# Two-layer graph attention: layer 2's source scores through DRAM and GpSimd, W2's column sums on ScalarE, the mean subtracted on two engines in turn

## The edit

Layer 2's source scores now go the way of layer 1's. GpSimd copies the four columns of a group into `cols2` (16 bytes in each partition), a DMA writes them to DRAM, a second DMA reads them back broadcast to 128 partitions (`arow2`, 256 KB), and GpSimd adds row and mask for each graph (`zpre2`), which ScalarE reads from SBUF. The bfloat16 split, its transposition, the copy of the rows and the two score matmuls are gone for the first 60 graphs. For the last four graphs VectorE makes a diagonal matrix of the column, and TensorE adds the mask and the product of ones with that diagonal (in float32) in PSUM; the first graph's layer 1 row is made in the same way. The sums over W2's products are made by ScalarE with an accumulating copy (eight instructions) in place of two VectorE reductions. The mean is subtracted by ScalarE for even graphs and by GpSimd for odd ones; before, ScalarE did it for all. The blocks of every loop body stand in another order and at other step offsets. The diff, cut to its core:

```diff
-        cols2_res = sb("cols2_res", [128, 4])
-        cols2_part = sb("cols2_part", [128, 2, 128], bf16)
-        rows2 = sb("rows2", [128, 2, N], bf16)
+        cols2 = sb("cols2", [128, 2, G])
+        arow2 = sb("arow2", [128, 2, G * N])
+        zpre2 = sb("zpre2", [128, 2, N])
...
+        a2_scr = nc.dram_tensor("a2_scr", [NG, N, G], fp32, kind="Internal").ap()
...
-        FIRST, LAST = -5, 100
+        FIRST, LAST = -25, 71
...
+                    g = (t + 3) // G
+                    wait(sp, "cols2_ready", g + 1)
+                    sp.dma_start(a2_scr[g], cols2[:, g % 2]).then_inc(S[f"col2_out{g % 2}"], 16)
...
+                    wait(sp, f"col2_out{g % 2}", 16 * (g // 2 + 1))
+                    wait(sp, "zpre2_ready", G * (g - 1))
+                    sp.dma_start(arow2[:, g % 2], a2_scr[g].rearrange("s a -> (s a)").partition_broadcast(128))\
+                      .then_inc(S[f"row2_in{g % 2}"], 16)
...
-                    w2_low()
-                if t == 12:
-                    w2_products()
-                b = t - 20
+                if t % G == 2 and group((t - 2) // G) and (t - 2) // G < NG - 1:
+                    g = (t - 2) // G
+                    wait(pool, "xl2_ready", G * (g + 1))
+                    wait(pool, f"col2_out{g % 2}", 16 * (g // 2))
+                    pool.tensor_copy(cols2[:, g % 2], xl2[:, g % 3, :, DO]).then_inc(S["cols2_ready"], 1)
...
                         .then_inc(S["h1T_lo_ready"], 1)
-                if t == 11:
+                b = t - 4
+                if graph(b) and b < NB - G:
+                    g, c = b // G, b % G
+                    q = b % 2
+                    wait(pool, f"row2_in{g % 2}", 16 * (g // 2 + 1))
+                    wait(pool, f"maskT_in{g % 2}", 16 * (g // 2 + 1))
+                    wait(pool, "z2_ready", b - 1)
+                    pool.tensor_tensor(zpre2[:, q], arow2[:, g % 2].rearrange("p (s a) -> p a s", a=G)[:, c], maskT[:, g % MS, c], ALU.add)\
+                        .then_inc(S["zpre2_ready"], 1)
...
-                    wait(pool, "xl2_ready", G * (g + 1))
-                    wait(pool, "rows2_done", g - 1)
-                    split(xl2[:, g % 3, :, DO], cols2_res[:, :], [cols2_part[:, g % 2, NP * p:NP * p + 4] for p in range(3)],
-                          3 * g, "cols2_step", "cols2_ready")
...
+                if graph(b) and b % 2 == 1:
+                    g, c = b // G, b % G
+                    q = b % 2
+                    wait(pool, "mv_ready", b + 1)
+                    wait(pool, "hT_done", b - 1)
+                    pool.tensor_scalar(hn[:, q], xs[:, b * D:(b + 1) * D], mean_var[:, g % 3, c, 0:1], None,
+                                       ALU.subtract).then_inc(S["hn_ready1"], 1)
...
         @block.scalar
         def _(act):
+            def w2_column(side):
+                act.wait_ge(S["w2_prod"], side + 1)
+                for h in range(H):
+                    last = act.activation(w2_prod[side][:, h], w2_prod[side][:, h], ACT.Copy,
+                                          accum_out=w2[:, h, DO + side:DO + side + 1])
+                last.then_inc(S["w2_att"], 1)
...
+                b = t - 4
+                if graph(b):
+                    g, c = b // G, b % G
+                    q = b % 2
+                    wait(act, "zpre2_ready", min(b + 1, NB - G))
+                    wait(act, "e2_ready", b - 1)
+                    wait(act, "top2_ready", b - 1)
+                    if b >= NB - G:
+                        act.wait_ge(S[f"score2_done{c}"], 1)
+                    act.activation(z2[:, q], zpre2[:, q] if b < NB - G else p_xl[:, q, 0:128], ACT.Prelu,
+                                   bias=xl2[:, g % 3, c, DO + 1:DO + 2], alpha=SLOPE).then_inc(S["z2_ready"], 1)
+                if t == -10:
+                    w2_column(1)
...
+                b = t + 15
+                if graph(b) and b % 2 == 0:
+                    g, c = b // G, b % G
+                    q = b % 2
+                    wait(act, "nm_ready", b // 2 + 1)
+                    wait(act, "hT_done", b - 1)
+                    act.activation(hn[:, q], xs[:, b * D:(b + 1) * D], ACT.Identity, bias=neg_mean[:, g % 3, c:c + 1])\
+                       .then_inc(S["hn_ready0"], 1)
...
+                b = t + 9
+                if graph(b):
+                    q = b % 2
+                    if b == 0:
+                        act.wait_ge(S["sum0_ready"], 1)
                     wait(act, "xl1_ready", b + 1)
-                    wait(act, "zpre_ready", b + 1)
+                    wait(act, "zpre_ready", b)
...
-                    mm.then_inc(S["xl2_done"], 1)
-                if t % G == 2 and group((t - 22) // G):
-                    g = (t - 22) // G
-                    wait(pe, "cols2_ready", g + 1)
-                    nc.tensor.transpose(p_rows2, cols2_part[:, g % 2], ident_bf[:, :]).then_inc(S["rows2_done"], 1)
...
+                                             start=(h == 0 and n == 0), stop=False)
+                if t == 61:
+                    pe.wait_ge(S["diag2_ready0"], 1)
+                    wait(pe, "xl0_ready", NB)
+                    nc.tensor.matmul(p_xl[:, 0, 0:128], ident_bf[:, :], maskT[:, (NG - 1) % MS, G - 4, :], start=True, stop=False)
+                    nc.tensor.matmul(p_xl[:, 0, 0:128], ones[:, :], hn[:, 0, 0:128], start=False, stop=True)\
+                      .then_inc(S["score2_done0"], 1)
...
-                if graph(b):
-                    g, c = b // G, b % G
-                    q = b % 2
-                    if b == 0:
-                        pe.wait_ge(S["b2_ready"], 1)
-                    wait(pe, "e2T_ready", b - 1)
-                    wait(pe, "rows2_ready", g + 1)
-                    wait(pe, f"maskT_in{g % 2}", 16 * (g // 2 + 1))
-                    if b == 0:
-                        wait(pe, "rows2_ready", 1)
-                    nc.tensor.matmul(p_o2[:, q, 0:128], ident_bf[:, :], maskT[:, g % MS, c, :], start=True, stop=False)
-                    nc.tensor.matmul(p_o2[:, q, 0:128], pick[:, c, :], rows2[:, g % 2], start=False, stop=True)\
-                      .then_inc(S["score2_done"], 1)
...
+                    w1_attention()
+                b = t + 15
+                if graph(b):
+                    q = b % 2
+                    wait(pe, f"hn_ready{b % 2}", b // 2 + 1)
                     wait(pe, "hT_lo_ready", b)
...
+                    nc.tensor.matmul(p_o2[:, q, 256:512], e2T[:, q], xl2[:, g % 3, c, 0:DO], start=True, stop=True)\
+                      .then_inc(S["o2_done"], 1)
+                if t == -11:
+                    pe.wait_ge(S["diag0_ready"], 1)
+                    pe.wait_ge(S["const_ready"], 2)
+                    nc.tensor.matmul(p_turn[:, :], ones[:, :], zpre[:, 1], start=True, stop=True).then_inc(S["row0_done"], 1)
...
+                    wait(dve, "hT_done", NB)
+                    dve.tensor_scalar(hn[:, 1, 0:128], ident[:, :], xl2[:, (NG - 1) % 3, G - 3, DO:DO + 1], None, ALU.mult)\
+                       .then_inc(S["diag2_ready1"], 1)
+                if t == -10:
+                    dve.wait_ge(S["row0_done"], 1)
+                    dve.wait_ge(S["maskT_in0"], 16)
+                    dve.tensor_tensor(slots(zpre[:, 0]), slots(p_turn[:, :]),
+                                      maskT[:, 0, 0].unsqueeze(1).to_broadcast([128, 4, 128]), ALU.add).then_inc(S["sum0_ready"], 1)
```

More of the change, by code:

```diff
@@ L102, in preln_gat_residual_kernel @@
         w1T = z
-        w2_prod = [tile[:].rearrange("p a (b f) -> p (a b) f", b=2) for tile in (prob, probT)]
+        w2_prod = [tile[:].rearrange("p a (b f) -> p (a b) f", b=2) for tile in (elu_exp, h1T)]
         p_hT = pb("p_hT", [128, 512])
@@ L175, in body @@
                         load_adj(g)
-                b = t - 20
-                if graph(b):
[L178 to L189, removed]
+                if t % G == 1 and group((t + 3) // G) and (t + 3) // G < NG - 1:
+                    g = (t + 3) // G
+                    wait(sp, f"col2_out{g % 2}", 16 * (g // 2 + 1))
+                    wait(sp, "zpre2_ready", G * (g - 1))
+                    sp.dma_start(arow2[:, g % 2], a2_scr[g].rearrange("s a -> (s a)").partition_broadcast(128))\
+                      .then_inc(S[f"row2_in{g % 2}"], 16)
             for c in range(KC):
@@ L262, in layernorm_scale @@
                     .then_inc(S["rstd_ready"], 1)
[L264 to L271, removed]
-            def body(t):
-                b = t - 18
-                if graph(b):
-                    q = b % 2
-                    if b == 0:
[L278 to L284, removed]
+            def body(t):
+                b = t + 8
+                if graph(b) and b > 0:
                     g, c = b // G, b % G
                     q = b % 2
-                    wait(pool, f"arow_in{b % 4}", 16 * (b // 4 + 1))
+                    if b == 1:
+                        pool.wait_ge(S["row0_done"], 1)
```

(127 more changed lines are left out.)

405 lines of the change are left out of this document (189 added, 216 removed).

## What the kernel has to compute

```python
h = jnp.maximum(_layernorm(x, axis=-1), 0.0)             # x: (64, 128, 256)
mask = (adj > 0) | jnp.eye(N, dtype=bool)[None]          # adj: (64, 128, 128)

def gat_layer(x, mask, W, a_src, a_dst, bias, concat):
    B, N, _ = x.shape
    H, F = a_src.shape
    xl = (x @ W).reshape(B, N, H, F)
    asrc = jnp.einsum('bnhf,hf->bnh', xl, a_src)
    adst = jnp.einsum('bnhf,hf->bnh', xl, a_dst)
    e = jax.nn.leaky_relu(asrc[:, :, None, :] + adst[:, None, :, :], 0.2)
    e = jnp.where(mask[..., None], e, -1000000000.0)
    attn = jax.nn.softmax(e, axis=1)
    out = jnp.einsum('bsdh,bshf->bdhf', attn, xl)
    out = out.reshape(B, N, H * F) if concat else out.mean(axis=2)
    return out + bias

h = jax.nn.elu(gat_layer(h, mask, W1, att_src1, att_dst1, b1, concat=True))   # 4 heads of 128
h = gat_layer(h, mask, W2, att_src2, att_dst2, b2, concat=False)              # 1 head of 256
return x + h
```

## Where the time went without the edit

| what | value |
|---|---|
| time, median of 3 runs (lowest to highest) | 371.5 us (369.56 to 372.72) |
| the profiled execution, its own time | 369.68 us |
| the profiled execution, its span | 367.9 us |
| busy over the span: PE, PEld | 347.6 us (94%), 330.5 us (90%) |
| busy over the span: ACT, DVE, POOL | 331.1 us (90%), 320.6 us (87%), 278.7 us (76%) |
| from 0 to 50 us: PE, ACT, DVE, POOL busy | 37.16, 33.98, 35.76, 34.12 us |
| DMA share of 16 engines from 200 to 250 us | 0.46 |
| granted TensorE clock | full speed in all stretches but the last 8 us |
| last product of W2 with a low part ends, last result written by DVE | about 354 us, about 366 us |

### One profiled run, no edit

How to read it: one execution, slowest core, us unless ns; L and a number is a source line. 1 busy time by engine, 2 the same in 40 slices (tenths; PEclk the granted TensorE clock), 3 DMA queues, 4 the chain that set the end, 5 groups by cost and what they waited for, 6 DMA issues and landing times.

```text
span 367.9 us, 10667 instructions
## 1 busy us (share of the span) xinstructions
PE 347.6 (94%) x2801; PEld 330.5 (90%) x2801; DVE 320.6 (87%) x987; ACT 331.1 (90%) x1237; POOL 278.7 (76%) x307
## 2 busy tenths in 40 slices
PE   3868899999999999999999999999999999999984
PEld 3857799999999999999999999999999999997952
DVE  3588899899999989899999989999998988887765
ACT  3449999999999999999999999999999999999652
POOL 5467999997878777787878787787878788787620
PEclk9999999999999999999999999999999999999999
DMA  6677554545354554546354454435344243330112
GB/s 195 215 160 157 138 110 111 113 91 111 104 144 117 148 111 118 133 99 127 108 144 117 141 115 124 130 94 137 103 88 113 88 110 70 103 101 31 43 60 86
DMA packets 55114, 42.37 MB, mean 115 GB/s; under 512 B 20616, under 2 KB 46864, under 8 KB 55056
## 3 DMA queue, kind: packets, MB, share of 16 engines
q1 hardware_dynamic: 55040, 41.70, 44.2%
q10 hardware_dynamic: 16, 0.00, 0.0%
HBM read 31.07 MB, written 8.52 MB: 108 GB/s over the span
## 4 chain that ended last, share of the span: by engine, by line
POOL 45%; issue 28%; PE 14%; ACT 5%; DVE 4%; DMA 2%; POOLq 1%; SPq 0%; DVEq 0%; ACTq 0%
POOL h1T_lo L303 17%; POOL prob L281 13%; POOL zpre L290 8%; POOL rstd L261 4%; ACT e L356 2%; PE p_xl L501 2%; PE p_o L462 2%; PE p_o L477 1%; ACT z L408 1%; PE p_xl L553 1%; DMA maskT<-neg_mask 1%; PE p_xl L449 1%; DVE result L713 1%; PE p_xl L432 1%; PE p_hT L541 1%
## 5 line engine op out<-in xcount | busy, mean ns | idle before, releaser
L281 POOL TENSOR_TENSOR prob<-e,rden 128x512 f32<-128x512 f32 x64 | 66.7, 1042 | 49.9 <-DVE rden L707 48.7
L356 ACT ACTIVATE e<-z,minus_top 128x128 f32<-128x128 f32 x256 | 100.4, 413 | 0.0
L290 POOL TENSOR_TENSOR zpre<-arow,maskT 128x512 f32<-128x512 f32 x64 | 91.6, 1431 | 3.6 <-DMA maskT<-neg_mask 2.8
L303 POOL TENSOR_TENSOR h1T_lo<-h1T,h1T_hi 128x512 fp32r<-128x512 f32 x64 | 82.3, 1286 | 5.9 <-DVE h1T L588 5.9
L408 ACT ACTIVATE z<-zpre,xl 128x128 f32<-128x128 f32 x256 | 83.1, 419 | 0.7 <-POOL zpre L290 0.7
L462 PE MATMUL p_o<-probT,xl 128*128 128x128 f32 x512 | 68.7, 277 | 2.1 <-DVE h1T L588 2.1
L501 PE MATMUL p_xl<-w_hi,h1T_hi 128*128 128x258 f32 x256 | 69.3, 303 | 0.0
L462 PEld LDWEIGHTS p_o<-probT,xl 128*128 128x128 f32 x512 | 62.6, 192 | 3.0 <-issue 1.9
L501 PE MATMUL p_xl<-w_lo,h1T_hi 128*128 128x258 f32 x256 | 63.6, 281 | 0.0
L356 ACT ACTIVATION_READ_ACCUMULATOR e<-z,minus_top 128x1 f32 x256 | 54.7, 214 | 0.0
L501 PEld LDWEIGHTS p_xl<-w_hi,h1T_hi 128*128 128x128 f32 x256 | 48.6, 190 | 0.4 <-issue 0.4
(11 more groups left out here) (89 smaller groups left out, 927.0 us busy)
## 6 DMA issues: line engine op xcount, KB each, us to landing
arow<-a_scr SPq DMA_DIRECT2D x64, 256.0 KB, 3.9
out_dram<-result SPq DMA_DIRECT2D x64, 128.0 KB, 3.1
xs<-in_x_dram SPq DMA_DIRECT2D x15, 512.0 KB, 5.4
adj_raw<-in_adj_dram SPq DMA_DIRECT2D x16, 256.0 KB, 4.4
a_scr<-xl SPq DMA_DIRECT2D x64, 2.0 KB, 2.1
arow<-in_L_gnn_W_dram SPq DMA_DIRECT2D x2, 256.0 KB, 3.3
w<-in_L_gnn_W_dram SPq DMA_DIRECT2D x1, 512.0 KB, 7.2
xs<-in_x_dram SPq DMA_DIRECT2D x1, 384.0 KB, 5.6
```

What stands on the lines that cost most here:

```text
L281: pool.tensor_tensor(slots(prob[:, q]), slots(e[:, q]), rden[:, q].unsqueeze(2).to_broadcast([128, 4, 128]), ALU.mult)\
L290: pool.tensor_tensor(slots(zpre[:, q]), arow[:, b % 4].rearrange("p (s a) -> p a s", a=4), maskT[:, g % MS, c].unsqueeze(1).to_broadcast([ ...
L303: pool.tensor_tensor(h1T_lo[:, q], h1T[:, q], h1T_hi[:, q].bitcast(fp32), ALU.subtract)\
L356: last = act.activation(e[:, q, its], z[:, q, its], ACT.Exp, bias=minus_top[:, q, a:a + 1], accum_out=den[:, q, a:a + 1])
```

## Expected

The prediction took TensorE to bound the period: about 5.15 us per graph falls to 4.95, so 60 graphs give back up to 12 us, less 3 us for waits: 371.5 - 9 gives 362.5 us, range 354 to 371.

## Timing with the edit

The edit hardly moved the run time (+0.5%).

The changed kernel takes 372.62 us (median of 20 runs, 370.94 to 375.22), the kernel before 370.56 us in the same series (20 runs, 369.26 to 372.72). The ratio is 1.005, with a 95% interval from 1.003 to 1.0071: slower by half a per cent. The profiled execution spans 372.5 us, where that of before spans 367.9 us.

A forecast was written before the change was run, and what follows sets the result against it.

The forecast's parts named there:

- TensorE bounds the period, and two score matmuls less save about 0.2 us per graph: TensorE in the main loop: without two bfloat16 matmuls and a transposition, about 0.2 us per graph goes, period 5.15 to 4.95.
- ScalarE loses about 0.3 us per graph and no longer ties: ScalarE in the loop: half the mean's subtraction (525 ns every second graph) and the row copy go, some 0.3 us per graph.
- VectorE stays near 4.8 us: VectorE in the loop: its work per graph was to stay near 4.8 us.
- GpSimd goes from 4.15 to 4.7 us per graph plus gaps: GpSimd in the loop: adds about 0.36 us, and 0.5 every second graph, drops the split (about 0.2): 4.15 to 4.7 us.
- 3 us off for waits passed on: GpSimd, in order and nearly full, passes some waits on, so 3 us come off the gain of up to 12 us.
- The start and the end taken as even: Before and after the loop: TensorE's first row, ScalarE's eight sums and float32 score matmuls at the end, no net change.
- The strongest way to the other side: GpSimd's new work ahead of h1T_lo or prob becomes the bound: 5.25 us per graph, 377.5 us; slower by over 1%: 0.12.

The follow-up runs named there:

- the first four experiments: Changed kernel with one-input mask (368.05 us), mask at its old place (361.14), mean all on ScalarE (362.67); kernel before with mask at the new place (372.53).

## Looking back

### Why the prediction was wrong

**The main cause.** The change was to shorten the period, and it does; a wait that the reordered kernel brought in took it all back. VectorE's mask instruction, once per four graphs, makes from the adjacency the values that are added where there is no edge. It reads two tensors from SBUF, and beside most of GpSimd's large instructions it does not start until one of them has ended, often only where GpSimd pauses. It took a median of 0.68 us before and of 2.44 us after, up to 4.02 us. The sixteen of them add up to 33.0 us where 10.9 would do. With only the source of its second input changed to PSUM (and a wait for the product that stands there), at the same place in VectorE's order and with GpSimd busy for 99% of the time, the mask took 0.68 us every time and the kernel 358.8 us instead of 372.6. So the wait costs 13.8 us, 3.7% of the time. The Trainium skill, page "SBUF — State Buffer", section "SBUF: two separate sides", states the rule: VectorE and GpSimd share one pair of ports to SBUF, which an instruction of VectorE with two SBUF inputs (against one of GpSimd that reads SBUF), or in a two-port mode, takes for its whole length, and the other engine is shut out meanwhile. The traces agree for most of GpSimd's instructions: 0.68 us with one input in PSUM, up to 4.02 us with both in SBUF. They do not for GpSimd's subtraction of the mean, which reads SBUF too: with the mask one place earlier it ran beside that in eleven groups, took 0.68 us, and neither was held up. There the measurement decides.

**TensorE bounds the period, and two score matmuls less save about 0.2 us per graph: right in size.** With the wait gone, a group of four takes 19.9 us in place of 20.7, that is 4.98 us per graph in place of 5.18; the forecast was 4.95. TensorE has no idle time then, but ScalarE and GpSimd are busy for 99%, so which of the three sets the 4.98 us was not separated.

**ScalarE loses about 0.3 us per graph and no longer ties: not borne out.** ScalarE was busy for 48.4 of 50 us at 5.18 us per graph before, and for 49.4 of 50 at 4.98 with the mask's wait gone: 5.02 and 4.92 us per graph, a fall of 0.1 us, and a share that rose. The forecast had half of the mean's 525 ns and the copy of the rows in it; why the busy time fell by less was not followed up. What it did lose counts. With the mean put back on ScalarE for all graphs it was busy for all of 200 to 250 us, and a group of four took about 20.07 us in place of 19.92.

**"VectorE stays near 4.8 us": this step failed.** VectorE's busy time rose from 4.85 to 5.14 us per graph (49.5 of 50 us from 200 to 250 us), and with the mask's wait gone it was 4.82. The forecast was summed from the durations in the kernel before, where the mask takes 0.68 us, and a duration was taken for a property of the instruction. It was a property of the place. In the kernel before the mask stood just ahead of the reciprocal for which GpSimd's softmax product (prob) waits, so that GpSimd was idle while it ran (from 203.78 to 204.92 us, with the mask at 204.07). The change moved it behind the instruction that makes layer 2's input (h1T), where GpSimd goes from the sum of row and mask of layer 1 (zpre, 1.43 us) to the low part of h1T (h1T_lo, 1.3 us) to the new sum for layer 2 (0.5 us). That every loop body was reordered was known, and the forecast did not ask what would stand beside what.

**GpSimd goes from 4.15 to 4.7 us per graph plus gaps: right in kind, mis-sized in two terms.** The terms that were forecast, 0.36 us, half of 0.5 us, and 0.2 us off, add up to 4.56 and not to 4.7. The mean's subtraction measured 0.946 us, not 0.5, and layer 2's sum of row and mask 0.506 us, not 0.36; with these the same sum gives 4.93. With the mask's wait gone, GpSimd is busy for 99% of the time at 4.98 us per graph, which is 4.93. That alone would have cost nothing, as 358.8 us shows. Its harm was indirect: it closed the pauses in which the mask used to run. With the mean put back on ScalarE for all graphs, GpSimd had pauses again, the mask took a median of 0.684 us and the kernel 362.7 us.

**Place and load act together.** With the mask moved back to its old place, and all else as changed, the kernel took 361.1 us. With the mask at the new place in the kernel before, whose GpSimd idles for a fifth of the time, it took a median of 1.57 us and the kernel 372.5 us, against 370.5: a group of four still took 20.75 us, as VectorE had slack. Either alone costs about 2 us (372.5 against 370.5, and 361.1 against the 358.8 without any wait), and both together 13.8.

**"3 us off for waits passed on": the second step that failed.** The forecast did allow that GpSimd, nearly full, would hold others up, and put 3 us on it. The one such wait that the runs isolate, the mask's, cost 13.8 us.

**The start and the end taken as even: off by about 2 us.** With the mask's wait gone, the profiled execution is 11.0 us shorter than that of the kernel before. It takes 3.4 us longer to the first graph's product with W2, 13.2 us less from there to the last graph's, and 1.2 us less behind it. So the graphs gave back 13 us where 12 were forecast, and the start took 3 of them, which the forecast had booked as waits. By the medians the total would have lain 12 us below the kernel before (370.6 to 358.8), where 9 was forecast.

**The strongest way to the other side named the right engine and the wrong route.** It had GpSimd become the bound at 5.25 us per graph through its own work. The period did stay at 5.2 us, but not because GpSimd's work filled it; VectorE stood waiting for GpSimd inside an instruction, and GpSimd then waited for VectorE's reciprocal behind it.

### What to carry to other kernels

When work is moved to GpSimd, or blocks are reordered, look up which VectorE instructions read two tensors from SBUF (or one in a fast mode), and what GpSimd does where they will stand: their price is a matter of place. Such an instruction belongs where GpSimd waits anyway, best just ahead of what it waits for: that took this kernel from 372.6 to 361.1 us. With one of its inputs in PSUM it did not wait at all (358.8 us), but that run read whatever stood in PSUM, so that its mask is not the reference's; a kernel that keeps the right tensor there was not run. The sign in a profile is a long busy time and no wait: compare minimum, median and maximum of the same instruction before and after, since neither the list of waits nor a sum of busy times will tell.

### What the runs showed that was not expected

- A waiting VectorE instruction isn't let in at every boundary of GpSimd. The one at 195.42 us passed two (196.03 and 197.27) and got in at a pause; others got in at the first boundary, such as that of 175.48 us, which took 1.07 us while the h1T_lo beside it took 1.73 us. What decides it was not settled.
- Dropping an input doesn't free the way: the one-input form took 0.39 us when GpSimd had little to do, and up to 3.81 us beside it.
- A shift of 0.6 us in VectorE's order, one place earlier, took the time from 372.6 to 361.5 us. It was not a pause that let the mask in there: from the sixth group on it fell beside GpSimd's subtraction of the mean, which did not hold it, and the same pattern then came back in every group. So one small edit can look like 3%. Why that instruction is no hindrance, and zpre and h1T_lo are, was not tested.
- Behind the longest mask (4.02 us, from 89.49 us) the granted clock of TensorE fell. These are rows of the changed kernel (from and to in us, length, busy time of TensorE's matmuls, its weight loads, VectorE, ScalarE and GpSimd, granted clock, DMA share, GB/s):

```profile
60.00:100.00 40.00, 37.27 (x299) 36.32 (x298) 37.88 (x94) 35.64 (x132) 38.18 (x40) 0.96 0.52 110
```

```profile
92.00:94.00 2.00, 0.90 (x8) 0.66 (x7) 2.00 (x2) 1.91 (x7) 1.83 (x4) 1.00 1.02 177
94.00:96.00 2.00, 0.82 (x6) 0.85 (x7) 2.00 (x10) 0.37 (x2) 1.17 (x2) 0.94 0.38 71
96.00:98.00 2.00, 2.00 (x10) 1.82 (x9) 2.00 (x6) 2.00 (x11) 2.00 (x3) 0.50 0.52 83
```

  TensorE was busy for 1.7 of the 4 us from 92 to 96, and then had half the clock (1.2 GHz). The kernel before has no idle time on TensorE and full clock from 60 to 100 us.
- The clock is not what made the change slower. Of the 20 executions of the changed kernel, the eight with a mean granted clock of 0.999 or more took 370.9 to 372.2 us (median 371.3), the others 372.3 to 375.2. Nineteen executions of the kernel before, beside the first four experiments, show the like, though their ranges overlap: a median of 369.3 us for the ten at 0.999 or more and 371.0 for the nine below. So 2 us lie between the kernels at full clock too. Without the mask's wait two of four executions had full clock, at 358.0 and 358.8 us, so about 13 us of the 13.8 are the wait itself.
